# Perceiver layer on eight cores: the attention mask fetched first and spread by TensorE between the folds of the first weights

## The chip, the cores and the metric

The kernel runs on all eight cores of one Trainium2 chip. The cores don't talk to each other: each has its own inputs and writes its own part of the output. The time is that of the slowest core, in microseconds of the device.

## The reference

Three residual steps over x, 2 sequences of 128 tokens of width 256: cross attention to a context of 2048 vectors of width 128 per sequence, a state-space layer, and a mixture of experts. The change touches only the start of the first:

```
q = layernorm(x) @ Wq            # 16 heads of 128
k, v = ctx @ Wk, ctx @ Wv        # 8 kv heads, 2 query heads to each
scores = q @ k.T / sqrt(128);  scores = where(mask, scores, -inf)
x = x + softmax(scores) @ v @ Wo
```

The mask is one row of 2048 flags per sequence, the same for all heads and tokens.

## The kernel before

A core takes one sequence's context and a window of 128 rows of tokens. The keys are never formed: since scores are q Wk^T ctx^T, the query of a head is multiplied by its kv head's Wk, and the result meets the context directly. The 16 heads are 16 *units* (NU), two to a kv head. A unit's scores are 128 x 2048, in four banks of 512 (`bank_scores`, each three matmuls of split high and low parts: L457, L458, L461). VectorE adds the mask and takes the maximum (`mask_bank`, L1058), ScalarE takes the exponentials (L839), TensorE transposes the probabilities (`turn_probs`, L473), ScalarE and VectorE split them (L834, L1069), and TensorE multiplies them with the context (L486, L492).

The order of the work is written out by hand, for each engine by itself, and semaphores tie the engines together. Nothing is scheduled by a planner.

The start, engine by engine:

- DMA. SP's queue issues x, four quarters of the transposed context (`ctxT_raw`), the second weights, the context and more, in this order; its first wait (L285) is for the end of the first projection. ScalarE's queue issues the first head pair's weights `wqk[0]` (L882) and then the mask (L883), 2 KB as 16 rows of 128 flags.
- TensorE. 14 warm-up transposes of an identity (`keep_clock`, L529), which compute nothing that is used; the fold of the first head's Wq with Wk (`fold_weights(0)`, L416), four more warm-ups (WARM_FOLD), two transposes of the normalised x (L640), the fold of the second head (`fold_weights(1)`), the projection `project_q(0)` (L439), which needs the folded weights copied back by ScalarE (first head, L891) and VectorE (second head, L1096) and the transposed x copied by ScalarE (L893). Then it spreads the mask. The mask becomes a penalty, 0 or -1e30, of 16 x 128 in bf16 (`bias16`, L1099), and `spread_mask(j)` (L428) copies its rows over all 128 partitions by four matmuls per bank of 512; a copy to `pen` in SBUF follows (`take_pen` on ScalarE for banks 0, 2 and 3, L888; VectorE for bank 1, L1108). The spreads of banks 0 and 1 follow the projection, those of 2 and 3 stand among the scores of unit 0 and reuse the two PSUM banks of 0 and 1 (`pen_bank`).
- ScalarE. Copies of folded weights and x, the high parts of the context (`high_ctxT`, L879), and of the first projection (`high_qk(0)`, L874), for which the first scores wait.
- VectorE. Layer norm of x (`normalise`, L1039 to L1045), the copy of the second fold, the penalty, the low parts of the context (`low_copy`, L1049), then the masking of unit 0, bank by bank.

Unit 1's bank 0 is scored right behind unit 0's bank 0, in a PSUM bank of its own; scores wait in PSUM until VectorE has masked them.

## Time and profile before

| | before |
|---|---|
| median of 3 runs | 179.92 us (179.91 to 180.47) |
| the profiled execution | 179.81 us |
| its span on the slowest core (core 6) | 178.1 us (others 177.1 to 177.7) |
| TensorE busy | 172.0 us, 97% of the span |
| VectorE, ScalarE, GpSimd busy | 118.0, 102.8, 53.6 us |

Engines in the profile: PE is TensorE's matmuls, PEld its weight loads, DVE VectorE, ACT ScalarE, POOL GpSimd, SP the queue that issues most DMAs; a q behind a name is the queue's own instruction. A matmul of float32 shows as two records, and its duration includes its way through the pipeline, so that durations overlap; the chain of waits shows the time that each adds.

### The profile page before, as it was taken

The page shows a single profiled execution, that of the slowest core. Times are in us where ns is not written, and L with a number is a line of the kernel's source. Part 1 is how long each engine was busy: PE and PEld are TensorE (multiplying, and loading weights), DVE is VectorE, ACT ScalarE, POOL GpSimd, SP SyncE. Part 2 cuts the span into 40 slices and gives each one's busy share as a digit, 9 for nine tenths or more (in the row PEclk, how much of TensorE's full clock was granted, in tenths as well). Part 3 has the DMA queues.
Part 4 walks back from the last instruction along what each step waited for, and adds up shares of the span by engine and source line. Part 5 has one row for each costly group of instructions (what it writes and reads, how often), then busy time and mean ns, then how long its engine had stood idle before and what let it go on. Part 6 is the DMA issues. An engine that isn't in the chain of part 4 may idle for free.

```text
span 178.1 us, 3215 instructions; the slowest of 8 cores (177.1 to 178.1 us)
## 1 busy us (share of the span) xinstructions
PE 172.0 (97%) x1196; PEld 147.0 (83%) x1196; DVE 118.0 (66%) x386; ACT 102.8 (58%) x180; POOL 53.6 (30%) x71
## 2 busy tenths in 40 slices
PE   5999999999999999999999999999999999999992
PEld 5967888979898988898898888988889898996550
DVE  1389995597587576948793868396867356674541
ACT  2266855756565847564847485658557730695630
POOL 2102999052006400830091019003700441141100
PEclk9999999999999999999999999999999999999999
DMA  5998799914000220041004000200020992000000
GB/s 133 196 265 236 266 329 303 307 73 147 0 2 4 52 95 0 2 115 36 0 0 139 12 0 2 77 0 0 2 74 4 315 276 118 4 0 0 4 0 7
DMA packets 5523, 15.99 MB, mean 90 GB/s; under 512 B 772, under 2 KB 1796, under 8 KB 5124
## 3 DMA queue, kind: packets, MB, share of 16 engines
q1 hardware_dynamic: 5332, 15.46, 29.0%
q10 hardware_dynamic: 176, 0.33, 0.5%
q8 instruction: 9, 0.15, 0.3%
q14 instruction: 6, 0.05, 0.1%
HBM read 15.76 MB, written 0.03 MB: 89 GB/s over the span
## 4 chain that ended last, share of the span: by engine, by line
PE 92%; DVE 4%; issue 1%; POOL 1%; ACT 0%; DVEq 0%; POOLq 0%
PE tr_ps L473 16%; PE pv_ps L486 15%; PE sc_ps L457 9%; PE sc_ps L461 8%; PE sc_ps L458 8%; PE pv_ps L492 7%; PE misc_ps L439 4%; PE tr_ps L529 3%; PE sc_ps L486 2%; PE misc_ps L446 2%; PE sc_ps L810 2%; PE sc_ps L696 2%; PE sc_ps L529 1%; PE misc_ps L409 1%; PE misc_ps L408 1%; PE misc_ps L410 1%
## 5 line engine op out<-in xcount | busy, mean ns | idle before, releaser
L834 ACT CAST pt<-tr_ps 128x512 fp32r<-128x512 f32 x64 | 36.7, 588 | 43.7 <-PE tr_ps L473 43.6
L1069 DVE TENSOR_TENSOR pt<-tr_ps,pt 128x512 fp32r<-128x512 f32 x64 | 43.4, 688 | 15.5 <-ACT pt L834 15.5
L1058 DVE CUSTOM_DVE_ANT_0 probs<-sc_ps,pen 128x512 f32<-128x512 f32 x63 | 42.5, 686 | 15.9 <-issue 15.9
L486 PE MATMUL pv_ps<-pt,ctx_hi 128*128 128x512 f32 x112 | 43.8, 417 | 0.0
L473 PE MATMUL tr_ps<-ident,probs 128*128 128x128 f32 x256 | 37.4, 273 | 0.1
L473 PEld LDWEIGHTS tr_ps<-ident,probs 128*128 128x128 f32 x256 | 30.6, 141 | 6.1 <-issue 1.0
L839 ACT ACTIVATE probs<-probs,nmax 128x2048 f32<-128x2048 f32 x16 | 32.2, 2010 | 1.9 <-DVE nmax L1063 1.4
L492 PE MATMUL pv_ps<-pt,ctx_lo 128*128 128x256 f32 x112 | 31.3, 280 | 0.0
L338 POOL TENSOR_TENSOR outT_lo<-outT,outT_hi 128x256 fp32r<-128x256 f32 x7 | 5.1, 730 | 77.6 <-ACT outT_hi L847 77.6
L457 PE MATMUL sc_ps<-ctxT_hi,qk_hi 128*128 128x512 f32 x63 | 28.3, 450 | 0.0
L461 PE MATMUL sc_ps<-ctxT_hi,qk_lo 128*128 128x512 f32 x63 | 24.8, 394 | 0.0
L458 PE MATMUL sc_ps<-ctxT_lo,qk_hi 128*128 128x512 f32 x63 | 24.8, 393 | 0.0
L486 PEld LDWEIGHTS pv_ps<-pt,ctx_hi 128*128 128x128 f32 x112 | 21.1, 188 | 3.8 <-issue 0.3
L492 PEld LDWEIGHTS pv_ps<-pt,ctx_lo 128*128 128x128 f32 x112 | 21.2, 190 | 0.5
L461 PEld LDWEIGHTS sc_ps<-ctxT_hi,qk_lo 128*128 128x128 f32 x63 | 11.8, 188 | 2.8
L457 PEld LDWEIGHTS sc_ps<-ctxT_hi,qk_hi 128*128 128x128 f32 x63 | 11.9, 189 | 1.5
L458 PEld LDWEIGHTS sc_ps<-ctxT_lo,qk_hi 128*128 128x128 f32 x63 | 12.0, 190 | 0.8
L345 POOL TENSOR_TENSOR yacc<-yacc,y_new 128x256 f32<-128x256 f32 x14 | 10.4, 743 | 4.8 <-ACT y_new L863 4.2
L334 POOL TENSOR_TENSOR wvo_lo<-wvo_sb,wvo_hi 128x640 fp32r<-128x640 f32 x7 | 11.0, 1568 | 0.5
L529 PE MATMUL tr_ps<-ident 128*128 128x128 f32 x49 | 8.3, 330 | 1.9 <-POOL ident L317 1.9
L529 PEld LDWEIGHTS tr_ps<-ident 128*128 128x128 f32 x49 | 7.2, 174 | 2.5 <-POOL ident L317 1.8
L332 POOL TENSOR_TENSOR wvo_hi<-wvo_sb,zero 128x640 fp32r<-128x640 f32 x7 | 8.8, 1256 | 0.4 <-DMA wvo_sb<-in_wvo 0.4
(235 smaller groups left out, 236.3 us busy)
## 6 DMA issues: line engine op xcount, KB each, us to landing
w_sb<-in_w SPq DMA_DIRECT2D x1, 3072.0 KB, 13.0
w_sb<-in_w SPq DMA_DIRECT2D x1, 2992.0 KB, 21.5
wvo_sb<-in_wvo SPq DMA_DIRECT2D x8, 320.0 KB, 3.6
wqk_sb<-in_wqk SPq DMA_DIRECT2D x7, 320.0 KB, 4.8
win<-in_win_t SPq DMA_DIRECT2D x1, 1288.0 KB, 12.5
ctxT_raw<-in_ctx_t SPq DMA_DIRECT2D x4, 256.0 KB, 7.1
wout<-in_wout_t SPq DMA_DIRECT2D x1, 512.0 KB, 8.4
wqk_sb<-in_wqk ACTq DMA_DIRECT2D x1, 320.0 KB, 3.6
```

The source lines that it names most:

```text
L334: pool.tensor_tensor(wvo_lo[:, i % 2], wvo_sb[:], wvo_hi[:, i % 2].bitcast(F32), ALU.subtract).then_inc(wvo_split, 1)
L457: nc.tensor.matmul(score_bank(n, j), qk_hi[:, buf, cols], ctxT_hi[:, js], start=True, stop=False)
L458: nc.tensor.matmul(score_bank(n, j), qk_hi[:, buf, cols], ctxT_lo[:, js], start=False, stop=False)
L461: nc.tensor.matmul(score_bank(n, j), qk_lo[:, buf, cols], ctxT_hi[:, js], start=False, stop=True).then_inc(scores, 1)
L473: last = nc.tensor.transpose(tr_ps[:, g % 2, s * P:(s + 1) * P], probs[:, m % 2, t * P:(t + 1) * P], ident[:])
L486: nc.tensor.matmul(pv_bank(s).rearrange("p (z h t) -> p z h t", z=2, h=2)[:, :, heads], ctx_hi[:, t], pt[s % 2][:, t].rearrange("p (z h t) ...
L492: last = nc.tensor.matmul(pv_bank(s)[:, 0:2 * P], ctx_lo[:, t], pt[s % 2][:, t, 0:2 * P], start=False, stop=(t == ST - 1))
L529: nc.tensor.transpose(bank[:, 0:P], ident[:], ident[:])
L834: nc.scalar.copy(pt[(m // 2) % 2][:, 4 * g:4 * g + 4, c:c + P], tr_ps[:, g % 2].rearrange("p (s t) -> p s t", s=4)).then_inc(turned_hi, 1)
L839: nc.scalar.activation(probs[:, n % 2], probs[:, n % 2], ACT.Exp, bias=nmax[:, n % 2:n % 2 + 1], scale=1.0, accum_out=zsum[:, n:n + 1]).th ...
L1058: nc.vector.tensor_tensor_reduce(probs[:, n % 2, js], score_bank(n, j), pen[:, js], SCALE, -3e38, ALU.add, ALU.max, mx[:, n % 2, j:j + 1]) ...
L1069: nc.vector.tensor_tensor(buf[:, t4, 2 * P + c:3 * P + c], tr_ps[:, g % 2].rearrange("p (s t) -> p s t", s=4), buf[:, t4, c:c + P].bitcast ...
```

## The change

The mask's DMA is issued ahead of that of the first weights on ScalarE's queue. On TensorE the four warm-ups between the first fold and the transposes of x go, and the spreads of banks 0 and 1 take their place; the spreads of banks 2 and 3 stand between the second fold and the first projection. All four banks now have PSUM of their own (2 and 3 take the banks of the scores 2 and 3 of unit 0, so that those scores wait until the copy to `pen` is done), and the spreads no longer wait for a bank to come free. VectorE forms the penalty before it normalises x, copies bank 1 of the mask ahead of the second fold, and masks unit 0's bank 0 ahead of the last low part of the context. ScalarE's copies of the mask move ahead in the same way.

```diff
@@ -57,7 +57,7 @@
 HT_GROUP = (0, 1, 2, 2, 3, 3)
 EPS = 1e-5
 
-WARM_START, WARM_FOLD, WARM_OUT, WARM_SSM, WARM_TURN, WARM_MOE, WARM_PARTS, WARM_VAR, WARM_ACTS = 14, 4, 6, 17, 2, 11, 2, 2, 8
+WARM_START, WARM_OUT, WARM_SSM, WARM_TURN, WARM_MOE, WARM_PARTS, WARM_VAR, WARM_ACTS = 14, 6, 17, 2, 11, 2, 2, 8
 
 
 def cross_attention_ssm_moe(nc, x, live_row, ctx, ctx_t, mask, wqk, wvo, wv_t, win_t, small_by_row, small_by_head, wout_t, w1, w2, out):
@@ -260,7 +260,7 @@
             return (sc_ps[:, 3 - 2 * h] if s == LAST else misc_ps[:, h * D:(h + 1) * D])[:, 0:D]
 
         def pen_bank(j):
-            return (pv_ps[:], tr_ps[:, 1])[j % 2]
+            return (pv_ps[:], tr_ps[:, 1], sc_ps[:, 2], sc_ps[:, 3])[j]
 
         def score_bank(n, j):
             return tr_ps[:, 0] if (n, j) == (1, 0) else sc_ps[:, j]
@@ -422,8 +422,6 @@
                 if j == 0:
                     pe.wait_ge(pick_ok, 1)
                     pe.wait_ge(bias_ok, 1)
-                if j >= 2:
-                    pe.wait_ge(pen_ok[j - 2], 1)
                 for s in range(4):
                     last = nc.tensor.matmul(pen_bank(j)[:, s * P:(s + 1) * P], pick16[:, 4 * j + s:4 * j + s + 1].broadcast_to([ST, P]), bias16[:],
                                             start=True, stop=True)
@@ -450,6 +448,8 @@
                     pe.wait_ge(qkhi_ok, n // 2 + 1)
                 if n == 0:
                     pe.wait_ge(ctxT_low, j + 1)
+                    if j >= 2:
+                        pe.wait_ge(pen_ok[j], 1)
                 if n > 0 and (n, j) != (1, 0):
                     pe.wait_ge(masked, 4 * (n - 1) + j + 1)
                 cols, js = slice((n % 2) * P, (n % 2 + 1) * P), slice(j * BANK, (j + 1) * BANK)
@@ -568,13 +568,9 @@
                 if n == 0:
                     bank_scores(1, 0)
                 bank_scores(n, 1)
-                if n == 0:
-                    spread_mask(2)
                 turn_before(n, 0)
                 turn_before(n, 1)
                 bank_scores(n, 2)
-                if n == 0:
-                    spread_mask(3)
                 bank_scores(n, 3)
                 sums(i - 1, (0,))
                 turn_before(n, 2)
@@ -634,16 +630,17 @@
             pe.wait_ge(const_ok, 1)
             keep_clock(tr_ps[:, 1], WARM_START)
             fold_weights(0)
-            keep_clock(tr_ps[:, 1], WARM_FOLD)
+            for j in range(2):
+                spread_mask(j)
             pe.wait_ge(xn_ok, 1)
             for k in range(KT):
                 last = nc.tensor.transpose(tr_ps[:, 0, k * P:(k + 1) * P], xn[:, k * P:(k + 1) * P], ident[:])
             last.then_inc(xnT_ps, 1)
             fold_weights(1)
+            for j in range(2, NB):
+                spread_mask(j)
             pe.wait_ge(xnT_ok, 1)
             project_q(0)
-            for j in range(2):
-                spread_mask(j)
             for n in range(NU):
                 if n % 2 == 0:
                     even_slot(n)
@@ -879,8 +876,8 @@
                 nc.scalar.copy(ctxT_hi[:, js], ctxT_raw[:, js]).then_inc(ctxT_high, 1)
 
 
+            act.dma_start(mask_u8[:], mask.rearrange("(c p) -> c p", p=P)).then_inc(mask_in, 16)
             act.dma_start(wqk_sb[:, 0], wqk[0]).then_inc(wqk_in[0], 16)
-            act.dma_start(mask_u8[:], mask.rearrange("(c p) -> c p", p=P)).then_inc(mask_in, 16)
             nc.scalar.preload_act_table_set("natural_log_exp_and_others")
 
             def take_pen(j):
@@ -889,17 +886,17 @@
 
             act.wait_ge(fold_ps, 1)
             nc.scalar.copy(folded(0), sc_ps[:, 0, 0:KT * P].rearrange("p (k d) -> p k d", k=KT)).then_inc(fold_ok[0], 1)
+            take_pen(0)
             act.wait_ge(xnT_ps, 1)
             nc.scalar.copy(xnT[:], tr_ps[:, 0, 0:KT * P].rearrange("p (k t) -> p k t", k=KT)).then_inc(xnT_ok, 1)
             high_ctxT(0)
+            take_pen(2)
             high_qk(0)
             high_ctxT(1)
-            take_pen(0)
             high_ctxT(2)
+            take_pen(3)
             high_ctxT(3)
-            take_pen(2)
-
-            take_pen(3)
+
 
             for n in range(NU):
                 i, u = divmod(n, 2)
@@ -1088,24 +1085,25 @@
 
             dve.wait_ge(const_ok, 1)
             nc.vector.tensor_copy(pick16[:], ident[0:ST, 0:ST]).then_inc(pick_ok, 1)
+            dve.wait_ge(mask_in, 16)
+            nc.vector.tensor_scalar(bias16[:], mask_u8[:], -1.0, -MASKED, ALU.add, ALU.mult).then_inc(bias_ok, 1)
             dve.wait_ge(x_in, 16)
             normalise(xn, x_sb, 1, slice(0, P))
 
 
+            dve.wait_ge(pen_ps, 2)
+            nc.vector.tensor_copy(pen[:, BANK:2 * BANK], pen_bank(1)).then_inc(pen_ok[1], 1)
             dve.wait_ge(fold_ps, 2)
             nc.vector.tensor_copy(folded(1), sc_ps[:, 1, 0:KT * P].rearrange("p (k d) -> p k d", k=KT)).then_inc(fold_ok[1], 1)
 
-            dve.wait_ge(mask_in, 16)
-            nc.vector.tensor_scalar(bias16[:], mask_u8[:], -1.0, -MASKED, ALU.add, ALU.mult).then_inc(bias_ok, 1)
 
             for j in range(NB):
                 js = slice(j * BANK, (j + 1) * BANK)
                 low_copy(ctxT_lo[:, js], ctxT_raw[:, js], ctxT_hi[:, js], ctxT_high, j + 1, ctxT_low)
                 if j == 0:
                     low_qk(0)
-                if j == 1:
-                    dve.wait_ge(pen_ps, 2)
-                    nc.vector.tensor_copy(pen[:, BANK:2 * BANK], pen_bank(1)).then_inc(pen_ok[1], 1)
+                if j == NB - 2:
+                    mask_bank(0, 0)
             for n in range(NU):
                 i, u = divmod(n, 2)
                 if u == 0 and i >= 3:
@@ -1127,7 +1125,7 @@
 
                     dve.wait_ge(q_ps, 1)
                     nc.vector.tensor_copy(qT[:], misc_ps[:, 0:2 * P]).then_inc(q_ok, 1)
-                for j in range(NB):
+                for j in range(1 if n == 0 else 0, NB):
                     if n == 1 and j == NB - 1:
                         low_qk(1)
                     mask_bank(n, j)
```

## Rows read from the trace of the kernel before

**Rows 1.** The page, chain that ended last: share of the span by engine.

```profile
PE 92%; DVE 4%; issue 1%; POOL 1%; ACT 0%; DVEq 0%; POOLq 0%
```

**Rows 2.** Cores: span and granted clock.

```profile
core 2: 177.1 us, clock 0.996
...
core 6: 178.1 us, clock 1.000
```

**Rows 3.** Timeline, PE, core 6, start: start us, us, engine, line, operation, tiles.

```profile
9.79 0.50 PE L457 MATMUL sc_ps<-ctxT_hi,qk_hi 128*128 128x512 f32 x1
```

**Rows 4.** Timeline, PE, core 2, start.

```profile
4.89 0.63 PE L416 MATMUL sc_ps<-wqk_sb 128*128 128x128 f32 x4
...
8.84 0.50 PE L457 MATMUL sc_ps<-ctxT_hi,qk_hi 128*128 128x512 f32 x1
```

**Rows 5.** Chain of waits, core 6, in order of time: start us, us, what.

```profile
5.95 0.85 PE tr_ps L529 x4
6.81 0.43 PE tr_ps L640 x2
7.23 0.86 PE sc_ps L416 x4
...
8.12 0.44 DVE wqk_sb L1096
...
8.60 0.71 PE misc_ps L439 x4
9.31 0.32 PE pv_ps L428 x4
9.63 0.22 PE tr_ps L428 x4
...
11.45 0.23 PE sc_ps L457
...
12.15 0.32 PE pv_ps L428 x4
12.47 0.43 PE sc_ps L457
...
14.58 0.89 PE misc_ps L439 x8
...
18.12 0.87 PE tr_ps L473 x8
```

**Rows 6.** Timeline, ACT, core 6, start, its queue's DMA issues included.

```profile
0.79 0.40 ACTq L882 DMA_DIRECT2D wqk_sb<-in_wqk  x1
1.22 0.45 ACTq L883 DMA_DIRECT2D mask_u<-in_mask  x1
...
9.35 0.37 ACT L874 CAST qk_hi<-misc_ps 128x256 fp32r<-128x256 f32 x1 [1.19 <-PE misc_ps L439]
```

**Rows 7.** DMA issues, core 6: KB each, us from issue to landing.

```profile
wqk_sb<-in_wqk ACTq DMA_DIRECT2D x1, 320.0 KB, 3.6
...
ctxT_raw<-in_ctx_t SPq DMA_DIRECT2D x1, 256.0 KB, 5.9
mask_u<-in_mask ACTq DMA_DIRECT2D x1, 2.0 KB, 4.5
```

**Rows 8.** Timeline, PEld, first fold, core 6, then core 1; idle time in brackets.

```profile
4.68 0.98 PEld L416 LDWEIGHTS sc_ps<-wqk_sb 128*128 128x128 f32 x4
...
4.92 0.93 PEld L416 LDWEIGHTS sc_ps<-wqk_sb 128*128 128x128 f32 x4 [0.22 <-DMA wqk_sb<-in_wqk]
```

**Rows 9.** Timeline, DVE, core 6, start.

```profile
5.59 0.41 DVE L1045 TENSOR_SCALAR xn<-x_sb,mv,rstd 128x256 f32<-128x256 f32 x1 [0.68 <-POOL rstd L323]
...
10.88 0.68 DVE L1108 CAST pen<-tr_ps 128x512 bf16<-128x512 f32 x1
...
14.76 0.69 DVE L1058 CUSTOM_DVE_ANT_0 probs<-sc_ps,pen 128x512 f32<-128x512 f32 x1
```

**Rows 10.** Timeline, SP's queue, core 6.

```profile
12.21 0.43 SPq L286 DMA_DIRECT2D wqk_sb<-in_wqk  x1
```

## The prediction

> **What bounds the kernel now.** I read the chain of waits first. TensorE carries 92% of the chain that ended last [rows 1], so what matters is whether its queue is ever short of work, and where. Next come the spans of the cores beside the start of each core's first score matmul. Core 2 starts its scores at 8.84 us and spans 177.1; core 6, the slowest, starts at 9.79 and spans 178.1 [rows 2 to 4]. The difference is 168.26 and 168.31 us, and it lies between 168.26 and 168.38 in all eight cores. So what follows the first score matmul takes the same time everywhere, and every microsecond of delay ahead of it is a microsecond of the end. The time is then the start of the scores on the slowest core, plus a stage in which only the first two units of work change.
>
> Why is core 6 late? Its four warm-up transposes behind the first fold take 0.85 us, 213 ns each, while eight transposes of the same shape at 18.12 take 0.87, 109 ns each [rows 5]. The granted clock reads 0.996 to 1.000 over the spans [rows 2], but these two rates stand as TensorE's two levels, 1.2 and 2.4 GHz. Core 6 is at the low one through its second fold (0.86 us from 7.23 to 8.09 [rows 5]). Core 2 does its first fold, the same work, in 0.63 us from 4.89 on, pipeline end included [rows 4]: it was at the high level from about 5.1. Both had run nothing but warm-up transposes before. So I take the moment of the rise as given from outside, near 8.0 on core 6.
>
> **The change, part by part, on core 6.** Times are of the profiled execution, 179.81 us (1.7 us around the span), 0.11 under the median of 179.92.
>
> *The load of the first weights.* The issue of the mask takes 0.45 us and now stands first, so that of the weights starts 0.43 later [rows 6]. They land 3.6 us after their issue, at 4.39 [rows 7]; TensorE's load of them starts at 4.68, right behind the warm-ups, and on core 1 it already waits 0.22 us for that transfer [rows 8]. Moved by 0.43 they land at 4.82, and the first fold starts 0.14 late, say 0.2 with the wake-up. From below it is 0. From above: the mask's DMA issued at 1.22, the new place of the weights, took 4.5 us [rows 7], to 5.72, and weights that late cost about 1.1. I take 0.2, as moved by their own row.
>
> *The mask's arrival.* Ahead of everything else it should come before x does; its old 4.5 us would bring it to 5.3. VectorE now waits for it ahead of normalising x, which ended at 6.00 [rows 9]. TensorE will want that result only after the first two spreads, about 7.5. So a mask as late as 4.5 costs nothing, and at 5.3 still nothing.
>
> *Four warm-ups against two spreads.* A spread is four matmuls of 16 rows. In the old place the first bank took 0.32, the second 0.22 us; a score matmul behind a bank takes 0.43 in the chain where others take 0.23 [rows 5], so each group also costs 0.20 of exposed weight load. Two banks are 0.74 us at the high clock. At the low one no row shows them: 0.74 is the lower bound, twice that, 1.48, the upper; I take 1.4, close to the upper, since the transposes scale by 1.95. The warm-ups removed were 0.85: +0.55.
>
> *The transposes of x* stay at 0.43. With 0.2 and 0.55 they end at 7.98 instead of 7.23, just where the clock rises. The second fold then runs at the high clock, 0.44 instead of 0.86: -0.42, a gain that comes only from being late.
>
> *Two more spreads ahead of the projection.* Before, the second fold ended at 8.09, and the projection at 9.31, 1.22 later. It is 0.89 us of work where nothing interrupts it (the second projection); the rest was waiting for VectorE's copy of the fold, 8.12 to 8.56 [rows 5]. The spreads now cover that copy, so this stretch is 0.74 + 0.89 = 1.63: +0.41. VectorE's mask copy of bank 1 comes ahead of the fold's copy, but its spread ends well before the second fold does. ScalarE's copies of banks 0 and 2 fit ahead of what it owes TensorE, each some 0.6 us into its idle time.
>
> *From the projection to the scores.* The two banks that stood here go. They saved nothing: the scores started at 9.79, 0.07 behind the end of ScalarE's cast of the projection (9.35 + 0.37) [rows 3, 6], and they will still wait for it, now with TensorE idle for 0.48 us. Cost 0.
>
> Sum up to the first score: 0.2 + 0.55 - 0.42 + 0.41 = +0.74, scores at 10.53.
>
> *Out of the first unit of scores* go the spreads of banks 2 and 3. In the chain each costs 0.32 + 0.20, together 1.04 [rows 5], the upper bound of the gain. The lower one comes from VectorE, which is busy without a break there: it loses one copy of the mask, 0.68 us, and a wait of about 0.1 for the scores of bank 3, which it masks from 14.76 [rows 9]. Behind it hang the first exponentials and the next fold. The copies of the mask that the scores of banks 2 and 3 now wait for (with all of TensorE's queue behind them) are ready long before; what is late next is the fourth low part of the context, behind the masking of bank 0 that the change moves ahead of it: TensorE reaches that bank about when it is ready, with 0.2 of idle time at most. I take 0.75. What follows moves as a whole; of the transfers none is that close: SP issues the third weights at 12.21, behind a long issue [rows 10], while its condition, the end of the projection, comes at about 10.05.
>
> **Sum:** +0.74 - 0.75 = -0.01; 179.8 us, no change. Its own range: with spreads at 0.74 at the low clock, the fold no longer passes the rise and the scores start near 10.25 (6.15 + 0.74 + 0.43 + 0.77 to 0.86 + 1.63 + 0.48), 0.45 later; with the gain at 1.04 that makes -0.6. With the weights 0.5 late and 1.48 for the spreads it is about +0.3.
>
> The rise of the clock is where a rule would say otherwise. Core 2's row shows a rise after warm-up transposes alone [rows 4]. The Trainium skill, TensorE: Matmul & The Clock Gate, Part 4: PE-mode transpose, says that transposes don't count as activity for the clock gate. By it, real matmuls in the warm-ups' place should bring the rise forward; core 2 speaks against it, and the sum does without (rival 2).
>
> **Rivals.** (1) *TensorE alone counts* (chance 0.22): VectorE gives way, the full 1.04 comes back, and the spreads are cheap even at the low clock, near 0.74. Scores 0.45 later: 0.45 - 1.04, 179.2 us. For it: VectorE and TensorE are within 0.1 us of each other at bank 3; against it: a copy of 0.68 is all that VectorE loses. (2) *The clock rises earlier with spreads in it* (0.05): from 6.15 on all at the high level, 0.74 + 0.22 + 0.44 + 1.63 + 0.48: scores at 9.66, -0.13 - 0.75, 178.9. Against it: core 2. (3) *The weights' transfer meets the context's* (0.14): its issue now coincides with that of the first quarter of the context on SP's queue, where before only x ran beside it. That quarter, issued at 1.23, took 5.9 us [rows 7], to 7.1; the mask 4.5. Between the two, at 6.4, the first fold starts at 6.5 and ends at 7.35; the spreads cross the rise (8.38), the rest runs at the high clock (0.22 + 0.44 + 1.63 + 0.48), and the scores start at 11.15: +1.36 - 0.75, 180.4. Slower by 0.3% begins there, at a landing of about 6.3. For it: both transfers issued at that time were slow; against it: the mask stood behind 320 KB and the quarter behind x, while the weights have a queue to themselves but for 2 KB. (4) *The rise slips* (0.12): with the hole ahead of the first fold and 16-row spreads where full transposes stood, the clock stays low longer. With another 2.9 us, the distance between cores 2 and 6, the second fold, the spreads and part of the projection run at half pace (7.98 + 0.86 + 1.45, and the projection from 10.29 on crosses 10.9): scores at 11.96, +2.17 - 0.75, 181.2. For it: core 6 rises last anyway. Against it: core 1 had a hole of 0.22 [rows 8] and was not the slowest.
>
> **How the numbers follow.** The forecast has 0.47. Within 0.3%, 0.54 us, a measurement of this kernel can't tell a change. Faster holds rivals 1 and 2, 0.27; slower 3 and 4, 0.26. The range leaves out rival 2 and the far end of 4: 179.1 to 181.0. The forecast's own is 179.2 to 180.1.
>
> **What would show it.** In the changed profile's slowest core: the first fold's load waits for the weights' DMA and starts near 4.9 (later than 6.3: rival 3); the two first spreads take near 1.4 us at the low clock; the second fold takes about half of before; TensorE idles about 0.5 ahead of the first score, at 10.5; and span less score start is 167.5 to 167.6 instead of 168.3 in every core. A remainder of 167.3 would be rival 1; folds or spreads of the second group at half pace after 8.1, rival 4. I am wrong if that remainder doesn't fall, or if the start of the scores moves by less than 0.3 or more than 1.2 us.

## The result, and the profile after

The change makes the kernel slower: 191.19 us median (190.47 to 191.62), against 179.92 (179.91 to 180.47) for the kernel before on the same chip; the ratio is 1.0612, with an interval of 1.0564 to 1.0659, far outside the predicted 179.1 to 181.0 us. A fourth execution of the kernel before took 202.75 us; such slow executions, which other runs show with granted clocks down to 0.81 on the cores of one die, are left out of the medians and ratios here and below. The profiled execution took 190.47 us, and its slowest core is core 7.

The spans, which answer [rows 2]: no core is where it was, and they now lie 7 us apart.

```profile
core 5: 181.8 us, clock 0.981
...
core 7: 188.7 us, clock 0.991
```

The chain by engine, which answers [rows 1]: TensorE's share falls from 92% to 85%, DMA comes in with 3%, and VectorE rises from 4% to 6%.

```profile
PE 85%; DVE 6%; DMA 3%; issue 3%; ACT 1%; POOL 0%; ACTq 0%; DVEq 0%
```

TensorE's timeline, core 7, from the first fold to the first score (start us, us, engine, line, operation, tiles, idle time before it and what ended that); it answers [rows 3 to 5].

```profile
7.76 1.22 PE L416 MATMUL sc_ps<-wqk_sb 128*128 128x128 f32 x4 [2.66 <-DMA wqk_sb<-in_wqk]
8.91 0.60 PE L426 MATMUL pv_ps<-bias,pick 16*128 16x128 bf16 x4
9.31 0.63 PE L426 MATMUL tr_ps<-bias,pick 16*128 16x128 bf16 x4
9.87 0.69 PE L637 MATMUL tr_ps<-ident,xn 128*128 128x128 f32 x2
10.35 1.06 PE L416 MATMUL sc_ps<-wqk_sb 128*128 128x128 f32 x4
11.34 1.03 PE L426 MATMUL sc_ps<-bias,pick 16*128 16x128 bf16 x8
12.30 2.08 PE L437 MATMUL misc_ps<-xnT,wqk_sb 128*128 128x128 f32 x8
14.84 0.80 PE L457 MATMUL sc_ps<-ctxT_hi,qk_hi 128*128 128x512 f32 x1 [0.46 <-ACT qk_hi L871]
```

Two things are seen. TensorE stands idle for 2.66 us, because the first weights come late. And all that follows runs at half pace: the second fold takes 0.99 us from start to start, the projection 2.08. The scores start at 14.84 instead of 9.79.

All eight cores do the projection in 2.08 us, but there are two ways to it. On cores 0, 3, 4, 6 and 7 the first fold is at the low pace already (1.22 us), as the clock hasn't risen yet; the profile's granted clock reads 1.00 there all the same, so that this low level is seen by the durations alone. On cores 1, 2 and 5 the first fold is at the high pace (0.71), and behind it the granted clock falls to 0.50, from about 9 us to beyond 15. Core 5, with one window of time (busy us of each engine, then granted clock, DMA share, GB/s):

```profile
6.91 0.71 PE L416 MATMUL sc_ps<-wqk_sb 128*128 128x128 f32 x4 [1.81 <-DMA wqk_sb<-in_wqk]
...
10.00:12.00 2.00, 2.00 (x12) 1.80 (x10) 0.49 (x1) 0.59 (x1) 0.00 (x0) 0.50 0.99 315
```

ScalarE's queue, which answers [rows 6], and the landings (KB each, us from issue to landing), which answer [rows 7], both of core 7:

```profile
0.79 0.40 ACTq L879 DMA_DIRECT2D mask_u<-in_mask  x1
1.23 0.44 ACTq L880 DMA_DIRECT2D wqk_sb<-in_wqk  x1
```

```profile
ctxT_raw<-in_ctx_t SPq DMA_DIRECT2D x4, 256.0 KB, 6.8
wqk_sb<-in_wqk ACTq DMA_DIRECT2D x1, 320.0 KB, 6.5
...
mask_u<-in_mask ACTq DMA_DIRECT2D x1, 2.0 KB, 2.1
```

The mask is there at 2.9. The weights, issued 0.44 us later than before, land 2.8 us later on this core (7.7 against 4.9): they took 3.0 to 4.1 us over the eight cores of the kernel before, and now take 5.6 to 6.8.

Span less score start on core 7 is 188.7 - 14.84 = 173.86 us. Before, it was 168.26 to 168.38 on every core; I expected 167.5. So a second loss of the same size lies behind the scores' start. VectorE's timeline there, core 7:

```profile
11.79 0.68 DVE L1046 TENSOR_TENSOR ctxT_lo<-ctxT_raw,ctxT_hi 128x512 fp32r<-128x512 f32 x1
14.82 0.42 DVE L1046 TENSOR_TENSOR qk_lo<-misc_ps,qk_hi 128x256 fp32r<-128x256 f32 x1 [2.35 <-ACT qk_hi L871]
15.34 5.06 DVE L1046 TENSOR_TENSOR ctxT_lo<-ctxT_raw,ctxT_hi 128x512 fp32r<-128x512 f32 x2
20.33 0.68 DVE L1055 CUSTOM_DVE_ANT_0 probs<-sc_ps,pen 128x512 f32<-128x512 f32 x1
...
20.94 1.76 DVE L1046 TENSOR_TENSOR ctxT_lo<-ctxT_raw,ctxT_hi 128x512 fp32r<-128x512 f32 x1
```

And GpSimd's, on the same core:

```profile
15.19 1.89 POOL L351 TENSOR_TENSOR ctx_hi<-ctx_raw,zero 128x1024 fp32r<-128x1024 f32 x1 [10.33 <-DMA ctx_raw<-in_ctx]
17.16 2.69 POOL L353 TENSOR_TENSOR ctx_lo<-ctx_raw,ctx_hi 128x1024 fp32r<-128x1024 f32 x1
```

The low parts of the context (`ctxT_lo`) take 0.68 us alone, and up to 2.84 once GpSimd splits the context beside them. The three longer ones end at 17.63, 20.39 and 22.70, each 0.54 to 0.55 behind the end of one of GpSimd's instructions (17.08, 19.85, 22.15), as if they waited for that end. In the kernel before, all four of core 7 had ended by 12.1, two us before GpSimd began at 14.21:

```profile
10.85 1.28 DVE L1049 TENSOR_TENSOR ctxT_lo<-ctxT_raw,ctxT_hi 128x512 fp32r<-128x512 f32 x2
```

```profile
14.21 1.89 POOL L351 TENSOR_TENSOR ctx_hi<-ctx_raw,zero 128x1024 fp32r<-128x1024 f32 x1 [7.89 <-DMA ctx_raw<-in_ctx]
```

GpSimd waits for a DMA and moved by 1 us (15.19); VectorE's second low part stands behind the low part of the query (`qk_lo`), which waits for the first projection, so it moved from 9.64 to 15.34 and ran into GpSimd's work. TensorE waits for it; of core 7's waits (us in total, times, longest), the largest of TensorE:

```profile
PE sc_ps L457 <- DVE ctxT_lo L1046: 3.7, 3, 1.8
```

Two windows of core 7 show the clock beside that: TensorE works a third of the time at 18 to 20 us, and at 24 to 26, where it has work again without a break, it is granted half its clock.

```profile
18.00:20.00 2.00, 0.65 (x3) 0.19 (x1) 2.00 (x1) 0.00 (x0) 2.00 (x2) 1.00 0.07 17
...
24.00:26.00 2.00, 2.00 (x10) 1.95 (x9) 0.91 (x5) 0.65 (x1) 2.00 (x5) 0.50 1.06 353
```

The account, slowest core against slowest core, closes: the scores start 5.05 us later, what follows takes 5.55 longer (173.86 - 168.31), and 178.1 + 10.6 is the span of 188.7.

My theory after this had three links: the weights land late, because they are issued beside the context; the idle stretch and the 16-row spreads keep TensorE's clock low; the late scores push VectorE's low parts beside GpSimd's split. The rivals: that the mask in front of the weights on their queue is what delays them, that the spreads and VectorE's new order cost the time whatever the transfers do, and that something else holds the clock.

### The profile page after: what moved, and what is told of

Read it like the earlier page. It is cut to its first block, busy times and chain, and to the rows that moved or that the text cites. A ratio compares the mean times of both kernels' runs of the same rounds, so it can differ in the third digit from the quotient of the medians.

```text
span 188.7 us, 3209 instructions; the slowest of 8 cores (181.8 to 188.7 us)
## 1 busy us (share of the span) xinstructions
PE 175.9 (93%) x1192; PEld 149.4 (79%) x1192; DVE 123.1 (65%) x386; ACT 102.9 (55%) x180; POOL 54.5 (29%) x71
## 4 chain that ended last, share of the span: by engine, by line
PE 85%; DVE 6%; DMA 3%; issue 3%; ACT 1%; POOL 0%; ACTq 0%; DVEq 0%
PE tr_ps L473 15%; PE pv_ps L486 14%; PE sc_ps L457 8%; PE sc_ps L461 7%; PE sc_ps L458 7%; PE pv_ps L492 7%; PE misc_ps L437 5%; DMA wqk_sb<-in_wqk 3%; DVE ctxT_lo L1046 2%; PE sc_ps L486 2%; PE misc_ps L444 2%; PE sc_ps L807 2%; PE sc_ps L693 1%; PE sc_ps L529 1%; PE misc_ps L409 1%
## 5 line engine op out<-in xcount | busy, mean ns | idle before, releaser
L457 PE MATMUL sc_ps<-ctxT_hi,qk_hi 128*128 128x512 f32 x63 | 29.2, 463 | 4.2 <-DVE ctxT_lo L1046 3.7
L458 PE MATMUL sc_ps<-ctxT_lo,qk_hi 128*128 128x512 f32 x63 | 25.3, 402 | 0.0
L457 PEld LDWEIGHTS sc_ps<-ctxT_hi,qk_hi 128*128 128x128 f32 x63 | 12.1, 193 | 7.0 <-DVE ctxT_lo L1046 5.1
L437 PE MATMUL misc_ps<-xnT,wqk_sb 128*128 128x128 f32 x64 | 10.3, 313 | 0.0
L437 PEld LDWEIGHTS misc_ps<-xnT,wqk_sb 128*128 128x128 f32 x64 | 9.7, 226 | 0.7 <-issue 0.2
L529 PE MATMUL tr_ps<-ident 128*128 128x128 f32 x45 | 7.2, 322 | 1.9 <-POOL ident L317 1.9
## 6 DMA issues: line engine op xcount, KB each, us to landing
w_sb<-in_w SPq DMA_DIRECT2D x1, 3072.0 KB, 11.7
win<-in_win_t SPq DMA_DIRECT2D x1, 1288.0 KB, 12.5
```

Of the source, the lines that this page charges most:

```text
L437: last = nc.tensor.matmul(misc_ps[:, h * P:(h + 1) * P], wqk_sb[:, p % 2, k * 2 * P + h * P:k * 2 * P + (h + 1) * P], xnT[:, k], start=(k ...
L457: nc.tensor.matmul(score_bank(n, j), qk_hi[:, buf, cols], ctxT_hi[:, js], start=True, stop=False)
L458: nc.tensor.matmul(score_bank(n, j), qk_hi[:, buf, cols], ctxT_lo[:, js], start=False, stop=False)
```

## Experiments

### Why the weights land late

**The order alone.** The kernel before, with the two issues on ScalarE's queue exchanged and nothing else.

```diff
-            act.dma_start(wqk_sb[:, 0], wqk[0]).then_inc(wqk_in[0], 16)
             act.dma_start(mask_u8[:], mask.rearrange("(c p) -> c p", p=P)).then_inc(mask_in, 16)
+            act.dma_start(wqk_sb[:, 0], wqk[0]).then_inc(wqk_in[0], 16)
```

> The kernel before with one edit: the mask's DMA is issued ahead of the first weights' on ScalarE's queue. Theory (the weights, issued beside the first quarter of the context, share the DMA engines with it): the weights land 5.4 to 7 us after their issue as in the changed kernel, the first fold starts near 7 to 8 instead of 4.9, and most of the loss is here, 186 to 192 us. Rival (the loss comes from the new order on TensorE, holes and spreads ahead of the projection): the weights land 3 to 4.5 us after their issue and the time is 179.9 to 180.6.

Measured: 187.97 us, ratio 1.0424 (1.0347 to 1.0501). The weights land 6.2 to 6.9 us after issue, the first folds start at 7.45 to 8.18, the scores at 11.07 to 13.81. Five cores keep a remainder near 168.3; cores 2, 6 and 7 have 169.85, 172.6 and 172.4, with low parts of up to 2.85. So exchanging two lines makes some 8 of the 11 us, and it needs no change in TensorE's order for that. Core 2's timeline is worth a look beside that of the changed kernel:

```profile
7.89 1.22 PE L416 MATMUL sc_ps<-wqk_sb 128*128 128x128 f32 x4 [2.79 <-DMA wqk_sb<-in_wqk]
...
11.04 1.44 PE L439 MATMUL misc_ps<-xnT,wqk_sb 128*128 128x128 f32 x8
```

The idle stretch is the same, but four full-width warm-ups stand where the changed kernel has two spreads, and the projection (1.44 us) begins low and ends high. In the changed kernel it took 2.08, all at the low pace. On cores 1, 3 and 5 the clock is up at the first fold and falls behind it, although all the work up to the projection is of full width; core 5:

```profile
7.87 0.71 PE L416 MATMUL sc_ps<-wqk_sb 128*128 128x128 f32 x4 [2.77 <-DMA wqk_sb<-in_wqk]
...
10.21 1.95 PE L439 MATMUL misc_ps<-xnT,wqk_sb 128*128 128x128 f32 x8
```

```profile
10.00:12.00 2.00, 2.00 (x10) 1.86 (x9) 1.15 (x3) 0.49 (x1) 0.00 (x0) 0.50 1.04 327
```

So the clock can fall behind the idle stretch without thin spreads. It doesn't do so everywhere: core 0 idled for 2.46 us and did its projection in 1.21. And the clock is up again on core 5 before 12.5 us, where the changed kernel's core 5 is low past 15.

**The time of the issue, with nothing in front.** The kernel before, its weights first on the queue, but issued at 1.27.

```diff
+            act.wait_ge(const_set, 5)
             act.dma_start(wqk_sb[:, 0], wqk[0]).then_inc(wqk_in[0], 16)
```

> The kernel before, its order of DMAs kept (weights, then mask), but ScalarE waits for a memset of GpSimd, so that the weights are issued near 1.25 with nothing ahead of them in their queue. Theory (what matters is that the issue no longer comes before the context's): the weights land 5 to 7 us after their issue and the time is 185 to 192. Rival (the mask's small packets in front hold the queue): they land 3 to 4.1 us after their issue, at 4.3 to 5.4, and the time is 179.9 to 180.9.

Measured: 187.79 us in one execution. The weights land 5.3 to 6.7 us after issue. With nothing ahead of them they are as late: the rival that the mask in front delays them falls.

**The context out of the way.** The changed kernel, its weights still second at 1.23, with SP issuing the context only when x has landed, near 2.9.

```diff
             sp.dma_start(x_sb[:], x).then_inc(x_in, 16)
+            sp.wait_ge(x_in, 16)
```

> The changed kernel, but SP issues the four quarters of the context only when x has landed (near 3 us). Theory (the weights share the DMA engines with the context's packets): the weights land within 3.6 us of their issue, at 4.2 to 4.9, although mask and weights stand as in the changed kernel; the scores start near 10.5, and the time falls to 180 to 183, what is left being the context's own lateness. Rival (the mask in front, or the place in ScalarE's queue): the weights still land 5.4 to 6.8 us after their issue, and the time is 190 or more.

Measured: 183.92 us in one execution. The weights land 3.0 to 4.8 us after issue, where the changed kernel has 5.6 to 6.8. So it is the context beside them. The landing is up to 1.2 us later than expected, and the time is beyond the expected 183: cores 1 and 4 idle for 0.8 us ahead of their first fold and start their scores only near 13, at the low pace. The packets of core 7 between 3.5 and 4.0 us show how the two meet (packets, MB, share of 16 engines; q1 is SP's queue, q10 ScalarE's), the kernel before:

```profile
q1 hardware_dynamic: 54, 0.08, 77.0%
q10 hardware_dynamic: 54, 0.11, 56.2%
```

and the changed kernel:

```profile
q1 hardware_dynamic: 18, 0.04, 55.1%
q10 hardware_dynamic: 15, 0.04, 54.1%
```

In both, the two queues move about as many packets. The Trainium skill, DMA: Bandwidth & Descriptors, Queues, rings and completion order, says that each DMA engine takes turns between the queues, packet by packet; the pairs 54 and 54, 18 and 15 fit that, though not every half microsecond is so even (19 and 5 at 3.0 to 3.5 in the changed kernel). But 33 packets at 109% of the engines' time stand against 108 at 133%, so each occupies an engine about 2.7 times as long. This half microsecond is an extreme one: over the weights' time, 217 packets in the 3 us from 3 to 6 against 265 in the 1.5 from 3 to 4.5, it is about 1.8 times. Turn-taking alone doesn't make that; why the packets get longer stays open.

**The weights first again.** The changed kernel, with the mask issued by SP ahead of x.

```diff
+            sp.dma_start(mask_u8[:], mask.rearrange("(c p) -> c p", p=P)).then_inc(mask_in, 16)
             sp.dma_start(x_sb[:], x).then_inc(x_in, 16)
...
-            act.dma_start(mask_u8[:], mask.rearrange("(c p) -> c p", p=P)).then_inc(mask_in, 16)
             act.dma_start(wqk_sb[:, 0], wqk[0]).then_inc(wqk_in[0], 16)
```

> The changed kernel, but the mask is issued by SP's queue ahead of x, so that the first weights stand first on ScalarE's queue again. Theory: the weights land 3 to 4.1 us after an issue at 0.79, the first fold starts at 4.9 to 5.0, the scores start at 9.5 to 10.6, span less score start is near 167.5, and the time is that of the sum in the prediction, 179.2 to 180.3. Rival (the new order on TensorE is what costs): scores after 12, over 183 us.

Measured: 182.46 us (182.07 to 184.03), ratio 1.0147 (1.0063 to 1.0231). The weights land 2.8 to 3.5 us after issue and the first fold starts at 4.8 to 4.9 on all cores, as before. Nine of the 11 us are gone, so the order of transfers is the root. It isn't all, as the time is beyond the 180.3 expected: four cores start their scores at 9.28 to 10.53, but cores 1, 2, 5 and 7 at 11.7 to 11.8. Core 2 has no idle stretch at all until the projection's end, and is at the low pace throughout:

```profile
4.89 1.06 PE L417 MATMUL sc_ps<-wqk_sb 128*128 128x128 f32 x4
...
8.32 1.03 PE L427 MATMUL sc_ps<-bias,pick 16*128 16x128 bf16 x8
9.28 2.08 PE L438 MATMUL misc_ps<-xnT,wqk_sb 128*128 128x128 f32 x8
11.81 0.79 PE L458 MATMUL sc_ps<-ctxT_hi,qk_hi 128*128 128x512 f32 x1 [0.46 <-ACT qk_hi L872]
```

In the kernel before, the latest core rose near 8.0. So on such a core the spreads themselves seem to hold the clock. Core 7 differs: its clock is up at the first fold (0.61 us), TensorE then idles for 1.39 us, waiting for x, and the granted clock is 0.50 from 9 to 14 us.

### What holds the clock down

**Dummy matmuls of 16 rows.** The kernel before, its four warm-ups replaced by eight matmuls of 16 rows (the dimension that is summed over) whose result nobody reads.

```diff
-            keep_clock(tr_ps[:, 1], WARM_FOLD)
+            pe.wait_ge(pick_ok, 2)
+            for s in range(8):
+                nc.tensor.matmul(tr_ps[:, 1, (s % 4) * P:(s % 4 + 1) * P], pick16[:, s:s + 1].broadcast_to([ST, P]), thin16[:],
+                                 start=True, stop=True)
...
+            nc.vector.tensor_copy(thin16[:], ident[0:ST, :]).then_inc(pick_ok, 1)
```

> The kernel before with one edit: the four warm-up transposes behind the first fold are replaced by eight matmuls of 16 rows in bf16 that compute nothing that is used (0.96 us at the low clock as the spreads of the changed kernel, for 0.85). No hole is added and no transfer moved. Theory (16-row matmuls in the place of full ones hold the clock down): the cores whose clock would rise after them stay at 1.2 GHz past the first scores, these start at 11 to 12 there, and the time is 181.5 to 182.8; cores that had risen by 5 are as before. Rival (only idle time keeps the clock down): the scores start 0.0 to 0.2 later than before on every core, 179.8 to 180.4.

Measured: 181.87 us (181.09 to 182.66), ratio 1.0116 (1.0011 to 1.0221). Cores 0 to 4 start their scores at 9.1 to 9.4 as before; cores 5, 6 and 7 at 11.1, 10.8 and 11.0. On core 7, nothing is late, and the projection runs at the low pace (1.95 us, 1.21 in the kernel before on this core):

```profile
5.89 1.03 PE L640 MATMUL tr_ps<-thin,pick 16*128 16x128 bf16 x8
...
8.18 1.95 PE L440 MATMUL misc_ps<-xnT,wqk_sb 128*128 128x128 f32 x8
```

Cores 1 to 4 are at the high pace in the thin matmuls (0.61 to 0.62 us for eight), core 0 by their end, and they stay there; cores 5, 6 and 7 are low all through them (1.03 us) and stay low past 10 us, core 7 beyond 14.

**Wide spreads.** First, the changed kernel with the weights first, and SP issuing x, then the mask, then the context:

```diff
             sp.dma_start(x_sb[:], x).then_inc(x_in, 16)
+            sp.dma_start(mask_u8[:], mask.rearrange("(c p) -> c p", p=P)).then_inc(mask_in, 16)
...
-            act.dma_start(mask_u8[:], mask.rearrange("(c p) -> c p", p=P)).then_inc(mask_in, 16)
             act.dma_start(wqk_sb[:, 0], wqk[0]).then_inc(wqk_in[0], 16)
```

> The changed kernel, with the first weights first on ScalarE's queue, x first on SP's and the mask second there. Theory: x lands as before, the mask at 3 to 5, so that no hole stands ahead of the transposes of x; what is left is the clock. Cores whose clock rises by the end of the first fold start their scores at 8.9 to 9.6 with 167.5 behind them, the others at 11.8, and the time stays at 181.5 to 183. Rival (the holes that the late x made are all that is left): all cores start by 10.5, 178.9 to 179.9.

Measured: 182.88 us (182.06 to 183.69), ratio 1.0172 (1.0063 to 1.0281); scores at 10.1 to 10.3 on three cores, at 11.8 to 12.5 on five. Then the same with spreads of 128 rows, of which 112 are zeros:

```diff
-            bias16 = sbuf_in(staging)("bias16", [ST, P], BF16)
-            pick16 = sbuf_in(staging)("pick16", [ST, ST], BF16)
+            bias16 = sbuf_in(staging)("bias16", [P, P], BF16)
+            pick16 = sbuf_in(staging)("pick16", [P, ST], BF16)
...
+            nc.vector.memset(bias16[:], 0.0).then_inc(bias_ok, 1)
...
```

> As the kernel before in this call (mask second on SP's queue), but the spreads are matmuls of 128 rows, 112 of them zero; the number of matmuls, their columns and their type stay. Theory (the 16 rows are what holds the clock down): the clock rises as in the kernel before on every core, by 8, scores start at 9.2 to 10.5 with 167.5 behind them, 178.5 to 179.9. Rival (it is the type, or the gaps between short matmuls): as with 16 rows, 181.5 to 183.

Measured: 181.39 us, ratio 1.0089 (1.0060 to 1.0119), and seven cores at 9.43 to 10.26, with spans of 177.0 to 177.8. The eighth, core 2, got its weights 4.6 us after issue, idled 0.31, stayed low, and started at 12.13: the time is that core's, and it is beyond the 179.9 expected. The clearest pair are two cores that are alike, low and without idle time, up to the first spread. Core 6 with 16 rows:

```profile
4.89 1.06 PE L417 MATMUL sc_ps<-wqk_sb 128*128 128x128 f32 x4
...
7.33 1.06 PE L417 MATMUL sc_ps<-wqk_sb 128*128 128x128 f32 x4
...
9.28 2.08 PE L438 MATMUL misc_ps<-xnT,wqk_sb 128*128 128x128 f32 x8
```

and core 3 with 128:

```profile
4.89 1.06 PE L417 MATMUL sc_ps<-wqk_sb 128*128 128x128 f32 x4
...
6.96 0.61 PE L417 MATMUL sc_ps<-wqk_sb 128*128 128x128 f32 x4
...
7.86 1.11 PE L438 MATMUL misc_ps<-xnT,wqk_sb 128*128 128x128 f32 x8
```

In the two executions of each, five and three cores span more than 179.5 us with 16 rows, and one each with 128. So it is the 16 rows, not the type of the matmul or its place, that held most of the late cores; core 2 here has wide spreads and an idle stretch, and is low too.

**The idle stretch filled.** The changed kernel with 32 warm-ups instead of 14 ahead of the first fold.

```diff
-WARM_START, WARM_OUT, WARM_SSM, WARM_TURN, WARM_MOE, WARM_PARTS, WARM_VAR, WARM_ACTS = 14, 6, 17, 2, 11, 2, 2, 8
+WARM_START, WARM_OUT, WARM_SSM, WARM_TURN, WARM_MOE, WARM_PARTS, WARM_VAR, WARM_ACTS = 32, 6, 17, 2, 11, 2, 2, 8
```

> The changed kernel with 32 instead of 14 full-width transposes ahead of the first fold, so that TensorE has work while the first weights are still on their way. Theory (three causes: late weights, the idle stretch and the 16-row spreads that keep the clock low, VectorE's low parts meeting GpSimd's split): the first fold starts no earlier, 7 to 8 us; where TensorE works through to it the clock rises before 8 us, the folds and the projection run at the high level, the scores start at 10.5 to 12.5 us in place of 12.8 to 14.9, the low parts of the context mostly end before GpSimd begins, and what follows the scores' start takes 167.5 to 169.5: 180 to 183.5 us. Rival (the clock is held low by something that is not the idle stretch, as the spreads alone): the scores start at 12.5 to 15 us and the time is 185 to 191.

Measured: 182.11 us (181.93 to 182.29), ratio 1.0117 (1.0088 to 1.0147). The weights are as late as ever (5.9 to 6.9 us), the first folds start at 7.24 to 8.32. But all eight cores are high by then, the scores start at 11.4 to 12.4, every low part takes 0.68 to 0.69 us, and the remainder is 167.5 to 167.7. Core 7:

```profile
1.85 6.61 PE L529 MATMUL tr_ps<-ident 128*128 128x128 f32 x32 [1.85 <-POOL ident L317]
8.30 0.61 PE L416 MATMUL sc_ps<-wqk_sb 128*128 128x128 f32 x4
...
10.75 1.16 PE L437 MATMUL misc_ps<-xnT,wqk_sb 128*128 128x128 f32 x8
```

One constant takes back 9 of the 11 us. With the clock up, the whole change costs about 2, its late landing included (and on cores 4, 6 and 7 the longer warm-ups, which end after the weights have landed); the other 9 are the low clock and what follows from it. With the clock up and no idle time, thin spreads leave it up.

### What grows behind the scores' start

**GpSimd held back.** The changed kernel, GpSimd's split waiting until the four low parts are done.

```diff
+            pool.wait_ge(ctxT_low, NB)
             pool.wait_ge(ctx_in, 16)
```

> The changed kernel, but GpSimd starts to split the context only when VectorE has done all four low parts of the transposed context. Theory (VectorE's subtractions with two operands in SBUF slow down beside GpSimd's work): all four take 0.67 to 0.70 us instead of up to 2.8, span less score start is under 169.5 on every core, and the time is 184.5 to 187.5, with the scores still starting at 13 to 15. Rival (they are slow because of transfers into the memory, or of the low clock): they stay at 1.4 us and more, and the time is 190 to 192.

Measured: 185.68 us (185.03 to 186.33), ratio 1.0328 (1.0240 to 1.0415). The scores start as late as in the changed kernel (12.7 to 15.05), but the low parts are short again and the remainder is 167.8 to 169.1. Core 7, the low parts (shortest, median, longest in ns) and GpSimd's start:

```profile
L1047 DVE TENSOR_TENSOR ctxT_lo<-ctxT_raw,ctxT_hi x4: 679/687/693, 11.9 to 17.4; 128x512 fp32r<-128x512 f32 x4
```

```profile
18.20 1.89 POOL L352 TENSOR_TENSOR ctx_hi<-ctx_raw,zero 128x1024 fp32r<-128x1024 f32 x1 [13.33 <-DVE ctxT_lo L1047]
```

The meeting with GpSimd is worth some 5 us (191.2 against 185.7, on two chips; the ratios differ by 0.028), and the theory's third link holds.

### A version of both

The order of transfers of the kernel before, all four spreads ahead of the scores as in the change, but 128 rows wide and behind the second fold; four warm-ups stay behind the first. VectorE forms the penalty behind the layer norm. From the edit against the changed kernel, TensorE's order:

```diff
             fold_weights(0)
-            for j in range(2):
-                spread_mask(j)
+            keep_clock(tr_ps[:, 1], 4)
...
             fold_weights(1)
-            for j in range(2, NB):
+            for j in range(2):
                 spread_mask(j)
             pe.wait_ge(xnT_ok, 1)
             project_q(0)
+            for j in range(2, NB):
+                spread_mask(j)
...
```

> The kernel before with its order of transfers, and all four spreads ahead of the scores, each spread of 128 rows (112 of them zero): first fold, four warm-ups, transposes of x, second fold, spreads 0 and 1, projection, spreads 2 and 3. Theory: the weights land as before (3.0 to 4.1 us after issue), the first fold starts at 4.9 us on every core, the clock stays high once it is up, the scores start at 10.0 to 10.7 us on the late cores (9.8 before) and what follows takes 167.5 (168.3 before): 179.0 to 179.9 us. Rival (the spreads ahead of the projection cost more than the first unit of scores gives back, as the adds that take the mask in are the same work wherever they stand): 180.2 to 181 us.

Measured: 179.45 us (179.02 to 179.94, ten executions), ratio 0.9970 (0.9956 to 0.9983). It beats both kernels, the one before by 0.3%. The remainder is 167.5 to 167.9 on all cores, and no core starts its scores later than 9.73. Core 3, one of the two slowest (177.3):

```profile
6.12 0.61 PE L416 MATMUL sc_ps<-wqk_sb 128*128 128x128 f32 x4
7.57 0.38 PE L426 MATMUL pv_ps<-bias,pick 128*128 128x128 bf16 x4 [0.84 <-DVE bias L1094]
...
8.02 1.11 PE L437 MATMUL misc_ps<-xnT,wqk_sb 128*128 128x128 f32 x8
```

It waits 0.84 us for the penalty, as the mask landed 6.0 us after its issue, and the clock stayed up.

Without the four warm-ups, the folds back to back; VectorE now copies the second fold before it forms the penalty:

```diff
             fold_weights(0)
-            keep_clock(tr_ps[:, 1], 4)
+            fold_weights(1)
...
-            fold_weights(1)
...
```

> As the run before it, but without the four warm-ups: the two folds back to back, then the transposes of x, the spreads 0 and 1, the projection, the spreads 2 and 3. Theory: 0.55 us less work ahead of the scores, start of the scores at 9.3 to 10.0 us, what follows 167.5: 178.5 to 179.3 us. Rival (x or the mask lands after TensorE is through the folds, it stands idle, and the clock falls or does not rise): on the cores where that happens the scores start at 11 to 12 us, and the time is 180.5 to 181.5.

Measured: 179.69 us, ratio 0.9982 (0.9960 to 1.0004): not told apart from the kernel before. Its profile shows the scores starting at 9.06 to 9.66, hardly earlier than with the warm-ups (9.03 to 9.73); on seven cores TensorE waits 0.29 to 0.51 us for the penalty instead. The 0.55 us of work left out don't come back as time, short of the 178.5 to 179.3 expected; how much of that is VectorE's order was not tried apart.

The first version with its spreads at 16 rows, everything else kept:

```diff
-            bias16 = sbuf_in(staging)("bias16", [P, P], BF16)
-            pick16 = sbuf_in(staging)("pick16", [P, ST], BF16)
+            bias16 = sbuf_in(staging)("bias16", [ST, P], BF16)
+            pick16 = sbuf_in(staging)("pick16", [ST, ST], BF16)
...
```

> The version that measured 179.45 us, with its spreads back at 16 rows; the order of transfers and of all work stays, the four full-width warm-ups among it. Theory (rows of 16 delay the clock's rise where it has not come by then): cores that are at the high level before the first spread, near 7 us, are untouched, scores at 9.0 to 9.7; where the second fold still runs at half pace the projection does too and the scores start at 11 to 12 us, and then the time is 180.5 to 182. Rival (the warm-ups of full width bring the rise in time on every core, as the longer warm-up did, and the width of the spreads no longer matters): 179.2 to 179.8 us, no core later than 10 us.

Measured: 179.69 us in nine executions, ratio 0.9983 (0.9960 to 1.0005), and 184 us in two more, both with core 6 late. In the nine the rival was right: behind warm-ups of full width the thin spreads cost nothing that these times show. One of the two was profiled, and there core 6 is the theory's case: its weights landed 4.8 us after issue, TensorE idled 0.57, the second fold (1.06) and the projection (2.08) ran at the low pace, and the scores started at 12.88, where the other seven cores started at 9.36 to 10.12. No core of the version with 128 rows spans more than 178.2 in ten executions, but none of its profiled cores got its weights that late either (4.2 at most). Whether the width or the late landing made the two stays open.

## Why the prediction was wrong

Step by step.

- **The load of the first weights** is the step that failed first. I moved their landing by the 0.43 us of the issue and took 0.2, with 1.1 as the upper bound. Measured: the first fold starts 2.87 us later (7.76 on core 7, against 4.89 on core 6 before). The bound came from the mask, issued at 1.22 [rows 7]; but the mask is 2 KB and stood behind the weights on its own queue, so its 4.5 us say little of 320 KB beside the context. The row to look at was the next one in the same group: the context's first quarter, issued at the same moment, took 5.9 us. I read it only in rival 3, and even there between two values (a landing at 6.4). It was 7.7.
- **The rise of the clock "as given from outside, near 8.0"** failed. In the kernel before it came by 8.0 on every core. In the changed kernel all eight cores do the projection low: five had not risen yet, and three had risen by the first fold and fell again, behind the idle stretch. With 32 warm-ups all eight are high from the first fold on. Of the 7.08 us from the first fold to the scores, where the sum has 5.44, the projection is +1.19 (2.08 against 0.89), the second fold +0.55 and the second pair of spreads +0.22; the first pair took 0.96 instead of 1.4, -0.44, and the rest is +0.12.
- **Transposes and the clock.** Core 2's row [rows 4] was read rightly: the kernel with 32 warm-ups ran nothing but transposes before its first fold, and that fold took 0.61 us on core 7, the high pace. The Trainium skill, TensorE: Matmul & The Clock Gate, Part 4: PE-mode transpose, says that transposes don't count as activity for the clock gate; these transposes, which the profile lists as MATMUL, show otherwise.
- **"What follows moves as a whole; of the transfers none is that close"** failed, and it was the costliest: 6.3 us on core 7 (173.86 against 167.55). I looked at the third weights on SP's queue only. The context, for which GpSimd waits, arrives by its own clock; a stage that moves by 5 us meets engines that don't move with it. With the 2.67 beyond the 0.2 of the first step, the 1.64 of the second (1.19 + 0.55 + 0.22 - 0.44 + 0.12) and this 6.31, the difference to the sum, 10.6 us, is whole.
- **The gain of 0.75 behind the scores' start** was right in size, though no core of the changed kernel shows it (168.6 to 173.86 behind the scores' start): where nothing collides, the remainder is 167.5 to 167.7 in the kernel with 32 warm-ups, all cores, and 167.5 to 167.9 in the version that is faster, where the prediction has 167.5 to 167.6.
- **The projection to the scores** was right: TensorE idles 0.46 us for ScalarE's cast, where I had 0.48.
- **The rivals.** Rivals 3 and 4 were both true, at 0.14 and 0.12; they were held as exclusive and priced too low (180.4 and 181.2). The late landing makes the idle stretch that holds the clock: with both, at the measured start of the scores, the sum is 179.81 + 5.05 - 0.75 = 184.1, already beyond the range. The other 6.3 had no rival.

## What to carry to other kernels

A transfer that a tuned start hangs on is not moved by the length of the issue put ahead of it: read from the trace what will then run beside it, and take the landing time of its new neighbours as the bound. When a stage moves, list the engines and transfers that don't move with it, and look for work of theirs that it will now meet. In this start, idle time and thin matmuls on TensorE cost more than their own length, as the clock stayed or fell low behind them, and 18 more dummy transposes took back 9 us.

## What the runs showed of the hardware

- A transfer of 320 KB issued at 0.79 us, ahead of the context, takes 3.0 to 4.1 us in the kernel before, and 2.8 to 4.8 over all runs; the same issued at 1.23 to 1.27, beside the context, 5.3 to 6.9, whether or not another DMA is ahead of it on its queue.
- VectorE's `tensor_tensor` on 128 x 512 with both operands in SBUF took 0.68 us, and 1.76 to 2.84 beside GpSimd's on core 7; GpSimd's own took 2.69 instead of 2.40. The masking at 20.33, which reads one operand from PSUM, took its 0.68 beside the same GpSimd work. The Trainium skill, GPSIMD Engine Reference, Specifications, says that GpSimd shares its SBUF interfaces with VectorE and contends with VectorE's instructions that have two SBUF inputs; the trace agrees, in both directions.
- TensorE's clock, on cores where it was low, stayed low over matmuls of 16 rows in which the engine had no idle time (core 6 of the kernel with the mask second on SP's queue, through its projection at 9.28 to 11.36), and rose in the same place with 128 rows (core 3, before 7 us). It also fell after it had risen: behind idle stretches of 1.81 to 2.92 us on three cores of the changed kernel (granted 0.50 from about 9 us), and behind a stretch with a third of the time busy on core 7 (0.50 at 24 to 26 us).
